# Attention block with routed adapters: third scores ahead of the values, a head without GpSimd, a new plan of the steps and a new tail

### Which function is being tuned?

```python
qkv = einsum('bsd,od->bso', x, w_qkv)          # 32 query heads, 8 key/value heads, 16 wide
q, k = rope(q), rope(k)
attn = softmax(where(causal, q @ k.T / 4, min))
x = layernorm(x + (attn @ v) @ w_o.T)
gate = softmax(x @ W_gate.T); thr = sigmoid(x @ W_thr + b_thr) / 8
w = relu(gate - thr); w = w / sum(w)           # where the sum is 0: divided by 1
h = einsum('nd,erd->ner', x, A_w)
x = layernorm(x + x @ W_base.T + b_base + 2 * einsum('ner,ne,eor->no', h, w, B_w))
```

### Which lines change?

In a step the third scores move from behind the early dense work to ahead of the values, and VectorE takes its third maximum right behind the other two. In the head GpSimd's work (low part of the second input, first splits, first rotation of the second sequence) goes to VectorE; two of the key copies go from ScalarE's queue to SyncE's; 44 instead of 12 products fill TensorE's wait; the loads of later inputs move. PLAN moves some quarters. In the tail the two last turns share one bank and one copy, the statistics of the tile before come ahead of them, and VectorE normalizes the last tile in halves, each stored by a queue of its own.

```diff
-WAIT_WARM = 12
+WAIT_WARM = 44
...
-    0: "q12.2 |", 1: "q12.3 | q20.0", 2: "q20.1 | q20.2", 3: "q20.3 q21.0 | q21.1", 4: "q21.2 | q21.3", 5: "q22.0 | q22.1",
-    6: "q22.2 | q22.3", 7: "q30.0 | q30.1", 8: "q30.2 | q30.3", 9: "q31.0 | q31.1", 10: "q31.2 | q31.3", 11: "w00.0 | w00.1",
-    12: "w00.2 w01.0 | w01.1", 13: "w01.2 |", 14: "w00.3 w01.3 |", 15: "| q32.0 q32.1", 16: "q32.2 | q32.3", 17: "y00 |",
+    0: "q12.2 |", 1: "q12.3 |", 2: "q20.0 | q20.1", 3: "q20.2 q20.3 | q21.0", 4: "q21.1 | q21.2 q21.3", 5: "q22.0 | q22.1",
+    6: "q22.2 | q22.3", 7: "q30.0 |", 8: "q30.1 | q30.2", 9: "q30.3 | q31.0", 10: "q31.1 | q31.2", 11: "q31.3 w00.0 | w00.1",
+    12: "w00.2 | w01.0", 13: "w01.1 |", 14: "w00.3 | w01.2", 15: "w01.3 | q32.0 q32.1", 16: "q32.2 | q32.3", 17: "y00 |",
...
 (SyncE, head)
+            sp.wait_ge(part_done[0], 3)
+            for s in range(2):
+                sp.dma_start(k_aug[0][s:ROWS:len(K_PARTS), :, :], part[0][:, R, :]).then_inc(aug_in[0], 16)
...
 (TensorE, step)
                     scores_t(j - LAG_ST, 2)
+                if first:
+                    scores(j, 2)
                 if third:
                     values(j - LAG_PV)
...
                 dense(j, False)
-                if first:
-                    scores(j, 2)
                 dense(j, True)
...
 (ScalarE, head: the key copies)
-                for s in range(len(K_PARTS)):
+                for s in range(2, len(K_PARTS)):
...
 (VectorE, head)
             rotate_add(0)
+            x_low(1)
             qkv(0, 1)
...
-            split_first(1)
-            split_first(2)
-            split_second(1)
-            split_second(2)
+            for i in range(3):
+                split_first(i)
+            for i in range(3):
+                split_second(i)
             qkv(1, 0)
+            rotate(3)
+            rotate_add(3)
...
 (VectorE, step)
                     maximum(j, 0)
                     maximum(j, 1)
+                    maximum(j, 2)
...
-                if first:
-                    maximum(j, 2)
...
 (VectorE, tail)
-            residual(("ffn", b - 1, 1))
-            turn(("hT", b, 0))
-            turn(("hT", b, 1))
-            moments(("ffn", b - 1, 1))
+            statistics(("ffn", b - 1, 1))
+            last_h_low()
             statistics(("ffn", b, 0))
             statistics(("ffn", b, 1))
+            variance(("ffn", b, 1))
+            last_normalize(("ffn", b, 1))
...
 (GpSimd, head)
-            x_low(1)
-            split_first(0, 0)
-            split_second(0, 0)
-            qkv(1, 0)
-            x_low(2)
...
 (GpSimd, tail)
-            for t in range(NT):
-                inverse_deviation(nth(("ffn", b, t), LN), t)
+            inverse_deviation(nth(("ffn", b, 0), LN), 0)
+            pool.wait_ge(var_done, 1)
+            pool.tensor_tensor(rstd[:, 1:2], var_eps[:, 1:2], half[:, 1:2], ALU.pow).then_inc(rstd_done, 1)
```

More of the change, by code:

```diff
@@ L62 @@
 EVACUATED = {0: HEAD[1:]}
-SPLIT_STEP = {(1, 0): 0, (1, 1): 1, (1, 2): 2, (2, 0): 6, (2, 1): 7, (2, 2): 7, (3, 0): 14, (3, 1): 15, (3, 2): 18}
+SPLIT_STEP = {(1, 0): 0, (1, 1): 1, (1, 2): 2, (2, 0): 6, (2, 1): 7, (2, 2): 8, (3, 0): 14, (3, 1): 15, (3, 2): 18}
 FILL_STEP = {1: 3, 2: 11, 3: 20}
 CHUNK_STEP = (2, 3, 4, 5, 6, 7, 8, 9, 10, 12)
-X_HIGH_STEP, X_LOW_STEP = 3, 6
+X_HIGH_STEP, X_LOW_STEP = 4, 5
 KINDS = {"q": "qkv", "w": "wo", "y": "yT", "a": "adapt", "f": "ffn", "h": "hT"}
@@ L156, in build @@
         v_step = sem("v_step")
-        k_full, rest_first = sem("k_full"), sem("rest_first")
+        k_full = sem("k_full")
         part_done = [sem(f"part_done{i}") for i in range(3)]
@@ L166, in build @@
         gate_act, gate_dve, hw_done = sem("gate_act"), sem("gate_dve"), sem("hw_done")
+        var_done, last_done = sem("var_done"), sem("last_done")
         dve_chain, pool_chain = sem("dve_chain"), sem("pool_chain")
@@ L345, in _ @@
                         load_chunk(n)
-                if j == 0:
-                    load_xT(3)
                 for b in range(B):
@@ L356, in _ @@
                         fill_max(b, t)
+                if j == 2:
+                    load_xT(3)
                 for b in range(1, B):
@@ L365, in _ @@
             for kind, b, t in dense_of(STEPS - 1) + dense_of(STEPS):
-                if kind == "ffn":
+                if kind == "ffn" and (b, t) != (B - 1, 1):
                     store(b, t)
-            for t in range(NT):
-                sp.wait_ge(stored[t], 16 * B)
+            sp.wait_ge(last_done, 1)
+            sp.dma_start(out[B - 1][:, 1, 0:S], s_of(B - 1)[:, 1, 0:S]).then_inc(stored[1], 16)
+            sp.wait_ge(stored[0], 16 * B)
+            sp.wait_ge(stored[1], 16 * (B + 1))
         @block.tensor
@@ L545, in turn @@
                     turn_rows(task, y_of(b)[:, t, :], ln_done, nth(("wo", b, t), LN) + 1)
-                if kind == "hT":
+                if kind == "hT" and (b, t) != (B - 1, 1):
                     take(task, TURN, turn_full, turn_free)
@@ L549, in turn @@
                     pe.transpose(turn_ps[:, 0:P], h_w[:, t, :], ident[:, :]).then_inc(turn_full, 1)
+                if kind == "hT" and (b, t) == (B - 1, 1):
+                    pe.transpose(turn_ps[:, P:2 * P], h_w[:, t, :], ident[:, :]).then_inc(turn_full, 1)
             def dense(j, late):
@@ L713, in split_second @@
             def split_second(b, i):
[L714 to L717, removed]
+                act.wait_ge(rest_done, 3 * b + i + 1)
                 act.activation(part[1][:, tiles_of(i), :], qk[:, tiles_of(i), :], ACT.Copy).then_inc(part_done[1], 1)
@@ L728, in _ @@
             split_first(0, 1)
+            split_first(0, 2)
             split_second(0, 0)
-            split_first(0, 2)
             split_second(0, 1)
@@ L739, in _ @@
             value_copy(0)
-            x_high(2)
             def layer_norm(task):
@@ L746, in layer_norm, with last_h_turned @@
                     normalize(nth(task, LN), y_of(b)[:, t, :], s_of(b)[:, t, :], t)
+            def last_h_turned():
+                act.wait_ge(turn_full, nth(("hT", B - 1, 1), TURN) + 1)
+                act.activation(late_hT[0][:, :, :].rearrange("p t q -> p (t q)"), turn_ps[:, 0:2 * P], ACT.Copy).then_inc(turn_hi, 2)
             for j in range(STEPS):
@@ L763, in _ @@
                         adapt((kind, b, t))
+                if j == 0:
+                    x_high(2)
                 if j < STEPS - 1 and 0 <= j - LAG_PV - 1 and (j - LAG_PV - 1) % 2:
@@ L790, in _ @@
             turn(("yT", b, 1))
-            layer_norm(("ffn", b - 1, 0))
             adapt(("adapt", b, 0))
             gate(b)
-            turn(("hT", b, 0))
-            turn(("hT", b, 1))
+            layer_norm(("ffn", b - 1, 0))
+            last_h_turned()
             layer_norm(("ffn", b - 1, 1))
             layer_norm(("ffn", b, 0))
-            layer_norm(("ffn", b, 1))
+            act.wait_ge(last_done, 2)
+            act.dma_start(out[b][:, 1, S:D], s_of(b)[:, 1, S:D]).then_inc(stored[1], 16)
         @block.vector
@@ L973, in turn, with rotate, rotate_add @@
                     turned(task)
-            def rotate(i):
-                tiles = 2 if i < 2 else 1
+            def rotate(n):
+                tiles = 1 if n == 2 else 2
                 sin = tables[:, 1:2, :].broadcast_to([P, tiles, S])
-                swapped = turned_pair(i)[0]
+                swapped = turned_pair(n)[0]
                 swap = swapped[:, 0:tiles * S].rearrange("p (i t) -> p i t", i=tiles)
                 chained(dve.tensor_tensor(swap, swap, sin, ALU.mult))
-            def rotate_add(i):
-                tiles = 2 if i < 2 else 1
-                swapped, roped_cos = turned_pair(i)
+            def rotate_add(n):
+                i = n % 3
+                tiles = 1 if i == 2 else 2
+                swapped, roped_cos = turned_pair(n)
+                if n == 3:
+                    dve.wait_ge(part_done[2], 3)
                 after_chained()
@@ L1000, in split_second @@
                 dve.wait_ge(part_done[1], i + 1)
-                dve.wait_ge(rest_done, i)
+                dve.wait_ge(rest_done, i + 1)
                 dve.tensor_tensor(part[2][:, c, :], qk[:, c, :], part[1][:, c, :], ALU.subtract).then_inc(part_done[2], 1)
@@ L1025, in statistics, with variance @@
                 moments(task)
+            def last_h_low():
+                dve.wait_ge(turn_hi, nth(("hT", B - 1, 1), ("yT", "hT")) + 1)
+                hi, lo = (x_[:, :, :].rearrange("p t q -> p (t q)") for x_ in late_hT)
+                dve.tensor_tensor(lo, turn_ps[:, 0:2 * P], hi.bitcast(F32), ALU.subtract).then_inc(turn_free, 2)
+            def variance(task):
+                n, t = nth(task, LN), task[2]
+                dve.wait_ge(stat_done, n + 1)
+                dve.tensor_scalar(var_eps[:, t:t + 1], mean_var[:, t, 1:2], EPS, 0.0, ALU.add, ALU.add).then_inc(var_done, 1)
+            def last_normalize(task):
+                kind, b, t = task
```

(9 more changed lines are left out.)

### What does the profiler show before the change?

The page is one execution under the profiler, slowest core; times in us unless marked ns, Lnnn a source line. Parts: engine busy times, 40 slices in busy tenths (PEclk is TensorE's granted clock), DMA queues, the critical chain, the costliest instruction groups (busy, mean ns, idle before and its releaser), DMA issues.

```text
span 249.1 us, 4969 instructions
## 1 busy us (share of the span) xinstructions
PE 216.1 (87%) x1892; PEld 163.0 (65%) x1892; DVE 172.7 (69%) x348; ACT 122.5 (49%) x239; POOL 127.9 (51%) x189
## 2 busy tenths in 40 slices
PE   6999299899879999799799888989988889888950
PEld 6999299787657666478575555767655456567830
DVE  7696154777949988776588786978879816665452
ACT  4654424576667645535556334445633555322322
POOL 4062467588495774674774335473433476223322
PEclk9999756999979999979999999999999999999995
DMA  6709650376111196002002910202000011100103
GB/s 232 276 12 250 137 171 0 99 215 182 43 45 48 51 236 160 4 0 88 3 1 63 226 33 3 88 4 85 1 1 4 15 71 45 42 0 3 42 0 126
DMA packets 14679, 19.35 MB, mean 78 GB/s; under 512 B 2496, under 2 KB 7872, under 8 KB 14656
## 3 DMA queue, kind: packets, MB, share of 16 engines
q1 hardware_dynamic: 13936, 18.71, 25.9%
q10 hardware_dynamic: 720, 0.33, 0.8%
HBM read 8.93 MB, written 2.10 MB: 44 GB/s over the span
## 4 chain that ended last, share of the span: by engine, by line
PE 56%; DVE 23%; ACT 7%; issue 5%; POOL 4%; DMA 2%; ACTq 1%; POOLq 0%; DVEq 0%
PE acc L382 8%; PE acc L384 7%; PE acc L383 7%; PE o_ps L521 7%; DVE neg_max L855 6%; PE score L476 6%; PE score L479 4%; PE st L501 3%; PE st L499 2%; DVE o_turn L872 2%; PE score L561 2%; ACT prob L644 2%; DMA k_aug<-part 2%; PE turn L537 2%; DVE o_turn L876 2%
## 5 line engine op out<-in xcount | busy, mean ns | idle before, releaser
L855 DVE TENSOR_REDUCE neg_max<-score 128x2 f32<-128x512 f32 (+1 forms) x96 | 62.7, 680 | 29.4 <-PE score L479 29.1
L644 ACT ACTIVATE prob<-st 128x512 f32<-128x512 f32 x96 | 53.6, 593 | 50.2 <-PE st L501 48.4
L1158 POOL TENSOR_SCALAR_AFFINE_SELECT prob<-prob 128x512 f32<-128x512 f32 x64 | 40.6, 642 | 51.4 <-ACT prob L644 50.4
L476 PE MATMUL score<-k_aug,q_aug 96*128 96x128 bf16 (+1 forms) x256 | 46.3, 257 | 7.0 <-DMA k_aug<-part 4.7
L479 PE MATMUL score<-mask_b,ident_b 128*128 128x128 bf16 x256 | 43.8, 226 | 0.0
L476 PEld LDWEIGHTS score<-k_aug,q_aug 96*128 96x128 bf16 x256 | 26.0, 102 | 17.1 <-DMA k_aug<-part 4.8
L521 PE MATMUL o_ps<-prob,v_one 128*32 128x128 f32 (+1 forms) x512 | 27.4, 331 | 1.3 <-POOL prob L1158 0.8
L479 PEld LDWEIGHTS score<-mask_b,ident_b 128*128 128x128 bf16 x256 | 26.1, 102 | 3.4 <-issue 0.2
L521 PEld LDWEIGHTS o_ps<-prob,v_one 128*32 128x32 f32 x512 | 13.8, 109 | 14.9 <-issue 8.3
L501 PE MATMUL st<-q_aug,k_aug 98*128 98x512 bf16 x64 | 20.0, 394 | 0.0
L1164 POOL TENSOR_TENSOR aT_lo<-attn,aT_hi 128x256 fp32r<-128x256 f32 x16 | 11.7, 729 | 14.5 <-ACT aT_hi L653 14.4
(11 more groups left out here) (233 smaller groups left out, 564.6 us busy)
## 6 DMA issues: line engine op xcount, KB each, us to landing
q_aug<-part SPq DMA_DIRECT2D x21, 256.0 KB, 3.5
xT_raw<-in_xT SPq DMA_DIRECT2D x4, 512.0 KB, 3.9
x_tok<-in_x SPq DMA_DIRECT2D x4, 512.0 KB, 3.7
k_aug<-part SPq DMA_DIRECT2D x19, 64.0 KB, 3.5
raw<-in_wo SPq DMA_DIRECT2D x4, 256.0 KB, 3.7
raw<-in_wb SPq DMA_DIRECT2D x4, 256.0 KB, 2.6
out<-raw SPq DMA_DIRECT2D x4, 256.0 KB, 2.0
out<-xT_raw SPq DMA_DIRECT2D x4, 256.0 KB, 2.0
```

Source lines behind the costliest of these rows:

```text
L476: pe.matmul(score[use % 2][:, i * width:(i + 1) * width], q[0:ROWS, R * g + r, t * P:(t + 1) * P], k[0:ROWS, g, 0:width], start=True, stop ...
L644: act.activation(prob[:, i, n * 512:(n + 1) * 512], st[use % 2][:, :], ACT.Exp, scale=SCALE).then_inc(exp_done, 1)
L855: dve.tensor_reduce(neg_max[:, n % 2, at:at + heads, t], score[use % 2][:, :].rearrange("p (h k) -> p h k", h=heads), AX.X, ALU.max, negat ...
L1158: pool.affine_select(out=v, in_=v, compare_op=ALU.is_ge, fill=0.0, base=0, pattern=[[0, R], [1, P]], channel_multiplier=-1).then_inc(maske ...
```

### How long did it take before?

| | before |
|---|---|
| profiled execution | 250.94 us |
| its span | 249.1 us |
| PE busy | 216.1 us (87%) |
| DVE busy | 172.7 us (69%) |
| ACT busy | 122.5 us (49%) |
| POOL busy | 127.9 us (51%) |
| DVE maxima (L855) | 96 of 680 ns, 29.1 us of idle time before them ended by scores |
| share of the chain that ended last | PE 56%, DVE 23%, ACT 7%, issue 5%, POOL 4%, DMA 2% |

### What was expected?

TensorE was taken to set the pace in the steps, at a granted clock of 0.83. Head -2.5, clock -3, tail -2.5 and steps +4 made -4, from 250.6 to about 246.5 us, between 240 and 252.

### Faster or slower?

New time over old: 1.074, so slower.

The changed kernel takes 270.65 us (median of six, 266.99 to 273.18) against 250.26 us (249.3 to 252.57): ratio 1.074, 95% interval 1.064 to 1.083.

A forecast was written before the change was run, and what follows sets the result against it.

The forecast's parts named there:

- the price of the new order: Steps: third scores wait for the first maximum, 0.1 to 0.2 us in each of 32 steps, more where VectorE is late: +4 us.
- the forecast's sentence on the other side: Steps: VectorE carries work into the next first maximum, TensorE waits 0.4 us a step, 13 us, about 255 us; slower 0.18.
- the sum: Whole kernel: -2.5 - 3 - 2.5 + 4 = -4, from 250.6 to about 246.5 us.
- The head: Before the steps: two key-copy issues on SyncE's queue save about 1.5 us, VectorE's add shrinks about 1 us; -2.5 us in all.
- The clock: Wait for the keys and 32 to 60 us: 32 more warm-up multiplications keep the clock from falling; -3 us.
- The tail: End: last weights' turns merge (-0.8 us), residual waits less for statistics, shift dropped, last tile stored in halves; -2.5 us in all.

### Why was the prediction wrong?

Forecast was 246.5 us, faster; measured 270.65 us, slower by 7.4% (ratio 1.074).

**The main cause** is the third scores ahead of the values. They reuse the bank of the step's first scores, so TensorE, which works in order, stands still until VectorE has taken the first maximum, and the values and dense work behind it stand still as well. In the changed kernel it waits 19.3 us for maxima, before 2.3 us. With only the old order of scores and maxima put back the changed kernel took 246.55 us (ratio 0.975 to the kernel before); with only the new order the kernel before took 265.63 us (1.056).

**The step that failed: the price of the new order.** The forecast saw that the third scores would wait for the first maximum, and put the steps at +4 us: 0.1 to 0.2 us in each of 32 steps for a short cover (the work that TensorE has between the first and the third scores), which alone makes 3.2 to 6.4. It named VectorE's coming late, but gave it no price of its own. VectorE is late: in every second step it divides the values of the step before (1.8 to 1.9 us from their read-out to the first maximum, 2.3 in the steps at 99, 146 and 194 us), often with statistics or gates ahead of that, and only then comes to the first maximum. Of the 27 waits for maxima, nine are over 0.5 us (2.10, 0.81, 1.62, 0.53, 2.73, 0.95, 1.13, 2.73 and 0.95) and make 13.5 us. Eight of the nine stand behind a division; ahead of the 2.10, at 59 us, stand the low parts of weights and inputs, 3.3 us. Even the forecast's sentence on the other side, 0.4 us a step, 13 us in all and 255 us, was too small.

The other eighteen waits, 0.23 to 0.46 us each, make the remaining 5.8 us. That this comes near the 4 us of the sum is luck: each is about twice as long as forecast, in fewer steps. The forecast counted the cover from the scores and not from the start of the maximum. In the rows that it read, the first of the two maxima began at 98.55 us and so ended at about 99.2, 0.4 us after the transposed product (98.82).

That the division ahead of the first maximum costs time, with VectorE's amount of work the same, is shown by the run that moved some 1.2 to 1.5 us of the division behind the next maxima: 264.16 us, ratio 1.041 instead of 1.074, and 10.8 us of waits instead of 19.3.

**What the trace of before had to say.** Its small wait of 2.3 us looks like a sign that VectorE is rarely late. But it was late there too: in the step at 135 us its first maximum began at 136.84 us, 1.9 us after the last product of keys and queries for the first two pieces had begun (2.6 us in the same step after), and TensorE did the values (from 135.77) and two dense quarters (from 136.56) before it needed the bank at 138.06. Those were the cover. The change took both out. With the third scores put just behind the values, the 0.86 us of the values alone brought the time to 258.99 us and the waits to 7.2 us.

**A loop.** VectorE's casts need the turn of the maxima, which TensorE makes behind the values; behind the casts VectorE has gates or statistics and, every second step, the division; behind that comes the next first maximum; for this the third scores wait, and the values now stand behind them. Before, the third scores were not in front of the values, so a late maximum did not hold the values up: in the step at 135 us they began at 135.77 us, 1.1 us before the maximum. Between the first and last read-out of the values the time went from 151.3 to 173.5 us, and VectorE's own idle time ahead of the maxima grew, from 29 to 43 us: it is not overloaded, it is waited for and waits in turn.

The Trainium skill (Perfetto Trace Analysis, Matmuls) says that independent matmul groups should rotate through PSUM banks, so that the evacuation of one overlaps the matmuls of the next. The traces agree, and add that two banks in rotation overlap only as much as stands between two uses: 0.30 us short in the ordinary step at 141 us, 2.73 in the one at 149.

**The rest of the sum.** The head was put at -2.5 us; the keys came 1.2 us earlier (29.0 against 30.2 us) in the changed kernel. The last copy on the way there is now started by SyncE's queue and not by ScalarE's, 2.2 us earlier (23.79 against 25.95 us), but it landed after 5.22 us instead of 4.22. (The issue of 1.19 us, which the forecast took for the last, was the fourth of five; the last took 0.63 us and lies within the 4.22.) In the six kernels with this head, the changed one and five variants of it, the keys came between 27.9 and 31.2 us. So the head gave nothing dependable, and up to the first read-out of the values no more than 0.7 us.

The clock was put at -3 us for 32 more warm-up products; the granted clock was indeed up when TensorE came back from its wait (0.97 against 0.70 from 25 to 32 us), but then it fell all the same, and from 32 to 60 us it was 0.80 after and 0.83 before. Nothing of that term is seen in the 0.7 us. It can be had, though: in the changed kernel with only VectorE's third maximum moved back the clock stayed at 1.00 up to 50 us, and the first read-out of the values came at 59.3 us instead of 62.97 (1.1 us of this is the keys' earlier landing). Between the read-outs that run then took 183.4 us, more than the 173.5 of the changed kernel.

The tail was put at -2.5 us and gave 1.8 (34.1 to 32.3 us from the last read-out of the values to the end): 0.7 up to the last turn, 0.3 from there to the last residual, 0.8 behind it. Head, clock and tail were thus worth about 2.5 us of the 8 forecast. With the old order the whole came to 246.55 us, where the sum without its +4 gives 242.6. That it is also the time forecast for the new order is a coincidence. With the old order the steps gained 2.5 us (151.3 to 148.8 us between the read-outs), which was not forecast; whether by the plan or by the clock, which was 1.00 from 60 to 120 us against 0.94, no run tells.

**The clock as a rival.** Between the read-outs the granted clock was 0.93 after and 0.98 before, and TensorE was busy 149.5 us instead of 137.9; in proportion to the clock about 7 of these 11.6 us would be its share, an estimate. So it is part of the loss in the profiled execution. It is not the main cause: with the order alone changed the clock there was 0.97, and the stretch still grew from 151.3 to 165.1 us, 9.4 of them idle; and in the changed kernel's best execution the mean granted clock was 0.964, above the 0.946 of the profiled execution before, while its span was still 264.5 us against 249.1. Why the clock is lower with the new order is not shown.

### What carries over to other kernels?

Before moving a producer forward, look at what stands between the two uses of its buffer, and hold it against the worst moment at which the consumer comes, not its mean duration: a wait of nearly zero can be the merit of the very work that is being moved. In an in-order queue, a blocked instruction blocks what is behind it, so one that may wait belongs behind work that is ready. And a wait in every second step points at the consumer's other work of that step; splitting that work, so that only its urgent part stays in front, got back 3.3 of the 7.4% here.

### What did the runs show of the hardware that was not expected?

- The clock fell though TensorE was nearly always busy. In the changed kernel it worked without a pause from 2.2 to 27.6 us, stood still for 1.5 us and then for 0.45 us, and at about 31.7 us the granted clock fell to 0.50, that is from 2.4 to 1.2 GHz, while the matmuls went on. Busy time by stretch, after (PE alone; granted clock, DMA share, GB/s):

```profile
25.00:31.70 6.70, 4.77 (x69) 0.99 0.60 150
31.70:37.00 5.30, 5.15 (x31) 0.50 0.00 0
```

  In the kernel before the clock was down already when TensorE came back from a wait of 4.66 us: a product of 128 columns took 0.11 us at 30.5 us, against 0.06 at 29.3 us after. So filling the wait kept the clock for some 2.7 us of the first steps and no longer. In the changed kernel and the five variants with its head, one trace each, the clock held in one: there the wait for the keys was 0.67 us, and the clock was 1.00 up to 50 us. In the five others the wait was 1.49 to 2.52 us, and from 32 to 37 us the clock was 0.50. No run changed that wait alone, so what brings the clock down is not shown. The Trainium skill (Perfetto Trace Analysis, Matmul Optimizations) says that the engine scales its power with its use, so that matmuls should run back to back; here they did but for the two pauses of 1.49 and 0.45 us, and the clock fell.
- A VectorE addition of two SBUF tensors beside a GpSimd subtraction took four times as long. Before, VectorE and GpSimd in the head:

```profile
13.19 2.55 POOL L1140 TENSOR_TENSOR aT_lo<-xT_raw,aT_hi 128x1024 fp32r<-128x1024 f32 x1 [1.13 <-ACT aT_hi L608]
...
13.49 2.80 DVE L988 TENSOR_TENSOR qk<-roped_cos,swapped 128x512 f32<-128x512 f32 x1
```

  After, with GpSimd out of the head, the same addition takes 0.69 us, from 13.70 on. Before, it began 0.3 us after the subtraction and ended 0.55 us after it, as if it had stood still until then. The next such pair did the same: an addition of 1.54 us, begun 0.5 us into a subtraction of 1.48 us, ended 0.55 us after it. Of the first addition's 2.80 us the chain had shown only 1.42. The Trainium skill (SBUF — State Buffer, Who interferes with whom) says that a VectorE instruction with two SBUF inputs contends with a GpSimd instruction that reads SBUF, and that one of them then waits for all of the other; these rows agree.
- The landing of the keys' last copy, the last piece of the chain ahead of the steps, took from its issue 5.22 us after, and between 4.44 and 6.45 us in the five other kernels with the same head, for the same copy of 64 KB. Before, where another queue started another copy of this size last, it took 4.22. What makes the difference is not shown.
